# Local attention: mask products in quarters, probabilities normalised before their transpose, value product written transposed

### What is the reference?

```python
q = l2norm(q) * qs; k = l2norm(k) * ksc          # then rotary tables on q and k
jt = concatenate([previous window, own window])   # 128 keys for 64 queries
mask = (it < jb) | (it > jb + w) | (jb == -1)
sim = einsum('bhwie,bhwje->bhwij', bq, bk2) * QK_SCALE
sim = where(mask, -finfo.max, sim)
attn = softmax(sim, -1)
out = einsum('bhwij,bhwje->bhwie', attn, bv2)
return out.transpose(...).reshape(b, n, INNER) @ Wo
```

### What was edited?

The mask is added by four products of 64 x 64 instead of two of 128 x 128: the identity holds 64 columns, and rows, output half and bank differ from quarter to quarter. The exponentials write their sums (`accum_out`), and VectorE divides the probabilities in SBUF before they are transposed. The value product has the values as weights and the probabilities as the moving side, so it comes out as (head dimension, tokens), two groups share one bank, and the transposes OT are gone. The column of ones is gone too. The order of steps changes: PT comes one group later, PV after the first projection of a group, and the extra projections (J 4 and 5) and Y move to the end of a group. The layout of the mask input follows; the code of the mask table and of removed buffers is left out here.

```diff
         def steps(t):
             p, n = t - 1, t + 1
             y = p % 2 == 1
-            seq = [("S", t, 0), ("sq", n, 0), ("max", t, 0), ("PV", p, 3), ("T", t, 2), ("rot", n, 0),
-                   ("exp", t, 0), ("nrm", p, 3)]
+            seq = [("S", t, 0), ("sq", n, 0), ("max", t, 0), ("PT", p, 3), ("copy", p, 3), ("T", t, 2),
+                   ("rot", n, 0), ("exp", t, 0), ("J", n, 1), ("halo", t, 1), ("evict", t, 2), ("PV", p, 3),
+                   ("nrm", t, 0), ("oh", p, 1), ("low", p, 1)]
             seq += [("J", n, 4), ("v", n, 0)] * y
             if FIRST_W <= t < FIRST_W + NWF:
                 seq += [("wh", t, 0), ("wl", t, 0)]
-            seq += [("halo", t, 1), ("evict", t, 2), ("PT", t, 0), ("copy", t, 0), ("J", n, 1)]
-            seq += [("S", t, 1), ("sq", n, 1), ("max", t, 1), ("PV", t, 0), ("T", t, 3), ("OT", p, 1),
-                    ("rot", n, 1), ("exp", t, 1), ("nrm", t, 0), ("evict", t, 3), ("oh", p, 1), ("low", p, 1)]
-            seq += [("J", n, 5), ("v", n, 1)] if y else [("J", n, 4), ("v", n, 0)]
-            seq += [("PT", t, 1), ("copy", t, 1), ("J", n, 2)]
-            seq += [("S", t, 2), ("sq", n, 2), ("max", t, 2), ("PV", t, 1), ("T", n, 0), ("rot", n, 2),
-                    ("exp", t, 2), ("nrm", t, 1), ("evict", n, 0)]
-            seq += [("Y", p, 0), ("yadd", p, 0)] if y else [("J", n, 5), ("v", n, 1)]
-            seq += [("xh", n + 1, 0), ("xl", n + 1, 0), ("PT", t, 2), ("copy", t, 2), ("J", n, 3)]
-            seq += [("S", t, 3), ("sq", n, 3), ("max", t, 3), ("PV", t, 2), ("T", n, 1)]
-            seq += [("Y", p, 1)] * y
-            seq += [("rot", n, 3), ("exp", t, 3), ("nrm", t, 2), ("halo", n, 0), ("evict", n, 1)]
-            seq += [("yadd", p, 1)] * y
-            seq += [("OT", t, 0), ("oh", t, 0), ("low", t, 0), ("PT", t, 3), ("copy", t, 3), ("J", n + 1, 0)]
+            seq += [("S", t, 1), ("sq", n, 1), ("max", t, 1), ("PT", t, 0), ("copy", t, 0), ("T", t, 3),
+                    ("rot", n, 1), ("exp", t, 1), ("J", n, 2), ("evict", t, 3), ("PV", t, 0), ("nrm", t, 1)]
+            seq += [("Y", p, 0), ("yadd", p, 0)] if y else [("J", n, 4), ("v", n, 0)]
+            seq += [("S", t, 2), ("sq", n, 2), ("max", t, 2), ("PT", t, 1), ("copy", t, 1), ("T", n, 0),
+                    ("rot", n, 2), ("exp", t, 2), ("J", n, 3), ("evict", n, 0)]
+            seq += [("Y", p, 1)] * y + [("PV", t, 1), ("nrm", t, 2)] + [("yadd", p, 1)] * y
+            seq += [("oh", t, 0), ("low", t, 0)]
+            seq += [("J", n, 5), ("v", n, 1)] * (not y)
+            seq += [("xh", n + 1, 0), ("xl", n + 1, 0)]
+            seq += [("S", t, 3), ("sq", n, 3), ("max", t, 3), ("PT", t, 2), ("copy", t, 2), ("T", n, 1),
+                    ("rot", n, 3), ("exp", t, 3), ("J", n + 1, 0), ("halo", n, 0), ("evict", n, 1),
+                    ("PV", t, 2), ("nrm", t, 3)]
+            seq += [("J", n, 5), ("v", n, 1)] * y
             return seq
...
-                    for par in range(2):
-                        nc.tensor.matmul(s_ps[:, par, 0:2 * P], W.ident16[:, :], W.mask16[:, int(t % NT == 0)].rearrange("p a n -> p (a n)"),
-                                         start=True, stop=False, skip_group_check=True)
+                    for w in range(2):
+                        kind = int(t % NT == 0 and w == 0)
+                        for par in range(2):
+                            rows = slice(par * LD, (par + 1) * LD)
+                            nc.tensor.matmul(s_ps[w * WIN:(w + 1) * WIN, par, 0:2 * P], W.ident16[rows, :],
+                                             W.mask16[rows, kind].rearrange("p a n -> p (a n)"),
+                                             start=True, stop=False, skip_group_check=True)
...
                 def PT(t, g):
                     n = NGRP * t + g
-                    pe.wait_ge(exp_ok, n + 1)
+                    pe.wait_ge(nrm_ok, n + 1)
...
-                    if n:
-                        pe.wait_ge(nrm_ok, n)
-                    for i in range(GH):
-                        for w, v in enumerate((vm, vt)):
-                            half = slice(w * WIN, (w + 1) * WIN)
-                            last = nc.tensor.matmul(o_ps[half, i * (LD + 1):(i + 1) * (LD + 1)],
-                                                    pT[:, n % 2, i, half], v[:, t % 2, GH * g + i, :],
-                                                    start=True, stop=True)
+                    if g % 2 == 0 and n:
+                        pe.wait_ge(out_ok, n // 2)
+                    for w, v in enumerate((vm, vt)):
+                        half = slice(w * WIN, (w + 1) * WIN)
+                        for i in range(GH):
+                            last = nc.tensor.matmul(
+                                o_ps[(i % 2) * LD:(i % 2 + 1) * LD, 2 * (g % 2) + i // 2, half],
+                                v[:, t % 2, GH * g + i, :], pT[:, n % 2, i, half], start=True, stop=True)
                     last.then_inc(pv_ok, 1)
-
-                def OT(t, half):
...
                         last = nc.scalar.activation(pr[:, n % 2, i, :],
                                                     s_ps[:, i % 2, (i // 2) * P:(i // 2 + 1) * P], ACT.Exp,
-                                                    bias=nb[:, t % 2, h:h + 1])
+                                                    bias=nb[:, t % 2, h:h + 1],
+                                                    accum_out=den[:, t % 2, h:h + 1])
...
                 def normalise(t, g):
                     n, four = NGRP * t + g, slice(GH * g, GH * g + GH)
-                    dve.wait_ge(pv_ok, n + 1)
-                    own(nc.vector.reciprocal(rs[:, t % 2, four], sums()[:, :, LD]))
...
+                    dve.wait_ge(exp_ok, n + 1)
+                    own(nc.vector.reciprocal(rs[:, t % 2, four], den[:, t % 2, four]))
+                    tt(pr[:, n % 2], pr[:, n % 2], bc(rs[:, t % 2, four], 2, [P, GH, P]), ALU.mult
                        ).then_inc(nrm_ok, 1)
```

More of the change, by code:

```diff
@@ L1655, in __init__ @@
         self.qk = sb("qk", [P, 4, LD])
-        self.ident16 = sb("ident16", [P, P], BF16)
+        self.ident16 = sb("ident16", [P, WIN], BF16)
         self.mask16 = sb("mask16", [P, 2, 2, P], BF16)
@@ L1756, in _ @@
                     take_low(nc, W.wa, n, raw[:, n])
-                nc.vector.tensor_copy(W.ident16[:, :], K.ident[:, :])
+                nc.vector.tensor_tensor(W.ident16[:, :], K.ident[:, 0:WIN], K.ident[:, WIN:P], ALU.add)
                 dve.wait_ge(masked, 16)
@@ L1782, in local_attention @@
         kT = sb("kT", [P, PAIRS, KEYS])
-        vt = sb("vt", [P, 2, LH, LD + 1])
-        vm = sb("vm", [P, 2, LH, LD + 1])
+        vt = sb("vt", [P, 2, LH, LD])
+        vm = sb("vm", [P, 2, LH, LD])
         pr = sb("pr", [P, 2, GH, P])
         nb = sb("nb", [P, 2, LH])
+        den = sb("den", [P, 2, LH])
         rs = sb("rs", [P, 2, LH])
         pT = sb("pT", [P, 2, GH, P])
-        o_sb = sb("o_sb", [P, INNER])
         raw = sb("raw", [P, 1, PIECE_COLS])
@@ L1793, in local_attention @@
         proj_ps, s_ps, t_ps = ps("proj_ps", [P, 2, 512]), ps("s_ps", [P, 2, 512]), ps("t_ps", [P, 2, 512])
-        pT_ps, o_ps = ps("pT_ps", [P, GH, P]), ps("o_ps", [P, 512])
-        sums = lambda: o_ps[:, 0:GH * (LD + 1)].rearrange("p (h d) -> p h d", d=LD + 1)
+        pT_ps, o_ps = ps("pT_ps", [P, GH, P]), ps("o_ps", [P, GH, P])
         def steps(t):
@@ L1819, in steps @@
+            seq += [("J", n, 5), ("v", n, 1)] * y
             return seq
         order = [x for t in range(-2, NA + 1) for x in steps(t) if 0 <= x[1] < NA]
-        turns = [x for x in order if x[0] in ("T", "OT", "Y")]
+        turns = [x for x in order if x[0] in ("T", "Y")]
         turn_no = {x: n for n, x in enumerate(turns)}
@@ L1956, in PV @@
                             pe.wait_ge(down_ok, 16 * t)
-                    if n:
-                        pe.wait_ge(nrm_ok, n)
-                    for i in range(GH):
-                        for w, v in enumerate((vm, vt)):
-                            half = slice(w * WIN, (w + 1) * WIN)
-                            last = nc.tensor.matmul(o_ps[half, i * (LD + 1):(i + 1) * (LD + 1)],
-                                                    pT[:, n % 2, i, half], v[:, t % 2, GH * g + i, :],
-                                                    start=True, stop=True)
-                    last.then_inc(pv_ok, 1)
-                def OT(t, half):
[L1968 to L1975, removed]
+                    if g % 2 == 0 and n:
[6 more added lines that the diff above has]
+                                v[:, t % 2, GH * g + i, :], pT[:, n % 2, i, half], start=True, stop=True)
+                    last.then_inc(pv_ok, 1)
                 def Y(t, m):
@@ L1985, in Y @@
                     last.then_inc(turn_ok, 1)
-                follow({"J": J, "T": T, "S": S, "PT": PT, "PV": PV, "OT": OT, "Y": Y})
+                follow({"J": J, "T": T, "S": S, "PT": PT, "PV": PV, "Y": Y})
             @block.scalar
```

(19 more changed lines are left out.)

### Where does the old version spend its time?

One profiled execution on the slowest core, in us unless ns is written; L12 is line 12 of the kernel. 1 busy time (PEld: TensorE's weight loads), 2 busy tenths in 40 slices (PEclk: granted clock), 3 DMA queues, 4 the chain that ended last, 5 costly groups with the idle time before them and its releaser, 6 DMA issues. The chain is left out here.

```text
span 5253.8 us, 83670 instructions
## 1 busy us (share of the span) xinstructions
PE 4269.3 (81%) x30225; PEld 3131.2 (60%) x30228; DVE 3050.1 (58%) x5824; ACT 2471.7 (47%) x5055; POOL 1838.9 (35%) x1408
## 2 busy tenths in 40 slices
PE   7535599998762366899899889988998899899988
PEld 3212287776420133677677767766776677667766
DVE  3554444443659684665566556655665566556655
ACT  1262333332333223565556556654665466546654
POOL 0000033222000000675077507750765076507650
PEclk7677699998875687999999999999999999999999
DMA  0000001110000001110111111111111011101111
GB/s 25 18 0 7 27 34 40 40 40 13 1 16 0 16 0 55 35 36 18 42 32 36 29 33 32 34 31 31 34 32 35 27 34 34 33 27 34 34 33 56
DMA packets 52212, 149.23 MB, mean 28 GB/s; under 512 B 10739, under 2 KB 13006, under 8 KB 47566
## 3 DMA queue, kind: packets, MB, share of 16 engines
q1 hardware_dynamic: 51799, 143.89, 9.7%
HBM read 90.06 MB, written 4.27 MB: 18 GB/s over the span
## 5 line engine op out<-in xcount | busy, mean ns | idle before, releaser
L1893 PE MATMUL la_proj_ps<-layer_wa,la_xs 128*128 128x512 f32 x3456 | 955.3, 413 | 102.5 <-DVE la_xs L2101 97.7
L1893 PEld LDWEIGHTS la_proj_ps<-layer_wa,la_xs 128*128 128x128 f32 x3456 | 616.6, 192 | 218.6 <-DVE la_xs L2101 102.9
L2082 POOL TENSOR_TENSOR la_rot<-la_rot,la_rb 128x512 f32<-128x512 f32 x384 | 494.9, 1289 | 594.8 <-DVE la_rb L2121 594.8
L2085 POOL TENSOR_TENSOR la_rn<-la_norm,la_minus_half 128x8 f32<-128x8 f32 x384 | 644.4, 1678 | 0.0
L2045 ACT ACTIVATE la_pr<-la_s_ps,la_nb 128x128 f32<-128x128 f32 x1536 | 438.0, 368 | 359.6 <-DVE la_nb L2134 359.6
L2134 DVE TENSOR_REDUCE la_nb<-la_s_ps 128x4 f32<-128x512 f32 x384 | 265.4, 691 | 540.8 <-PE la_s_ps L1934 538.8
L2264 PE MATMUL lf_gu<-lf_xh,layer_wf 128*128 128x512 f32 x1152 | 408.7, 417 | 45.5 <-DVE lf_xl L2380 45.5
L2090 POOL TENSOR_TENSOR la_rot<-la_rot,la_rn 128x512 f32<-128x512 f32 x384 | 400.5, 1043 | 30.1
L642 POOL TENSOR_TENSOR moe_hgw<-moe_hg,moe_share 128x512 f32<-128x512 f32 x144 | 190.7, 1324 | 503.9 <-ACT moe_hg L611 492.6
L2002 ACT ACTIVATE la_sq<-la_proj_ps 128x512 f32<-128x512 f32 x384 | 229.7, 598 | 224.0 <-PE la_proj_ps L1893 216.9
L1983 PE MATMUL la_t_ps<-la_oT,layer_wa 128*128 128x256 f32 x2304 | 308.5, 293 | 8.5 <-DVE la_oT L2154 8.5
(11 more groups left out here) (413 smaller groups left out, 9590.6 us busy)
## 6 DMA issues: line engine op xcount, KB each, us to landing
la_vm<-la_vt SPq DMA_DIRECT2D x186, 260.0 KB, 2.9
lf_raw<-in_l_wqkv SPq DMA_DIRECT2D x72, 256.0 KB, 2.6
moe_raw<-in_moe_w SPq DMA_DIRECT2D x9, 1536.0 KB, 7.5
la_raw<-in_l_w SPq DMA_DIRECT2D x54, 256.0 KB, 2.6
moe_share<-expert_weights SPq DMA_DIRECT2D x9, 1024.0 KB, 4.8
layer_tabs<-in_rotary SPq DMA_DIRECT2D x7, 1024.0 KB, 4.8
lf_raw<-in_l_wo SPq DMA_DIRECT2D x24, 256.0 KB, 2.9
first_raw<-in_l_wqkv SPq DMA_DIRECT2D x3, 1024.0 KB, 4.8
```

The costliest lines, as they stand in the source:

```text
L1893: last = nc.tensor.matmul(proj_ps[:, n % 2], xs[p][:, t % 2, c, :], W.wq(q, c, first, 512), start=(c == 0 and k == 0), stop=(c == C - 1 an ...
L2082: nc.gpsimd.tensor_tensor(part, part, rb[:, j % 2], ALU.add).then_inc(sum_ok, 1)
L2085: nc.gpsimd.tensor_tensor(dst, norm2[:, t % 2, j, :], minus_half[:, :], ALU.pow).then_inc(pow_ok, 1)
```

### How fast was the old version?

| | before |
|---|---|
| median of 3 runs | 5246.32 us |
| profiled execution | 5255.58 us (span 5253.8 us) |
| busy over the span | PE 81%, PE weight loads 60%, DVE 58%, ACT 47%, POOL 35% |
| busy at 3200 to 3300 us, inside an attention stage | PE 97.3%, weight loads 77.3%, DVE 69.7%, ACT 66.0%, POOL 69.7% |
| granted TensorE clock in that stretch | 1.00 of full speed |

### What did the forecast say?

TensorE, about 97% busy in the six local attention stages, was taken as the bound. About 230 us gained against 250 us of new waiting, +20 less a few us at each stage's end, gave 5245 us, range 5130 to 5330.

### Did it help?

Run time went up by 6.0%.

The changed kernel takes 5567.31 us (median of 4 runs, 5564.95 to 5577.23) against 5253.3 us of the kernel before beside it: a ratio of 1.0602, 95% interval 1.0573 to 1.0631, 314 us more. The profiled execution took 5565.91 us.

A forecast was written before the change was run, and what follows sets the result against it.

The forecast's parts named there:

- 192 waits of 1.3 us: First projections of four groups in eight wait on TensorE for their own group's rotation to free the bank: 250 us lost.
- gain and loss nearly cancel: In the six local attention stages, about 230 us leave TensorE's path and 250 us of waiting come in: +20 us.
- 69 us for the mask in quarters: Mask products on TensorE run side by side as quarters, 0.14 us instead of 0.32 us in 384 groups: 69 us less.
- 90 us for the transposes of the output: Output transposes leave TensorE's path, 0.47 us a turn over 192 turns: 90 us less.
- 71 us of waiting for exponentials: Probability transposes on TensorE come a group later, so their 71 us of waiting for exponentials ends.
- VectorE and ScalarE have room: VectorE (69% busy) and ScalarE (66%) can take the wider normalisation and the sums of the exponentials.
- The forecast's way to slower: Array shape changes around the moved value products cost another 0.2 us a group, about 5325 us; chance of slower 0.32.

### Why was the prediction wrong?

The forecast was no change (5245 us, at most 5330); the kernel took 5567 us, 6% more.

**The main cause, forecast in kind and too small.** The new order lets the first projection of about half the groups ask for a bank of PSUM (the memory that TensorE writes to) whose last reader is the rotation of its own group, and VectorE starts that rotation only behind the maxima of the group's scores. In the old order as many projections needed their own group's rotation, but another projection and probability transposes stood ahead of them. The forecast gave 192 waits of 1.3 us, 250 us. The trace has 226 with 333.9 us, 1.48 us each. With this wait alone taken away (the rotation reading the squares in SBUF, every step in its place) the kernel took 5281 us instead of 5567 us; with the extra projections put first it took 5262 us. So the wait makes some 290 of the 314 us.

**A term that was missing: the clock.** The sum held TensorE at full speed. With the waits, the granted clock in the attention stages fell from 1.00 to 0.95, and 96 us of clock were missing there, 8 us with the wait taken away. The account of that step closes: 334 us of idle time on the rotation went, 134 us of other waits came (transposes on the normalised probabilities 80, masks on copies 37, q/k transposes 11, tokens 6), and 88 us of clock came back: 288 us, against 286 us measured.

**The step that failed: "gain and loss nearly cancel".** The gain was set at 230 us, made of 69 us for the mask in quarters, 90 us for the transposes of the output and 71 us of waiting for exponentials, as if everything taken from TensorE shortened the kernel. It did not. With the wait taken away the kernel should have been 230 us faster than before; it was 22 us slower (5281 us, and 5259 us of the kernel before beside it).
- The mask was mis-sized: 69 us in the forecast, 48 us alone in the kernel before (5203 us). The quarters overlap well, but the gap ahead of the mask grew from 0.28 to 0.37 us.
- The transposes of the output did go, 89 us of weight loads. But the value products moved behind a projection, where 113 us of gaps stand ahead of them (57 us before), and the probability transposes moved behind the scores, with 36 us of gaps (no such gap before): 92 us that were left out of the sum. Against them, a projection now stands right ahead of only half of the masks, whose gaps came to 67 us in the new order and to 135 us in the old one with quarters. So the gaps of the whole order are only some 25 us more than with the quarters alone, and they are not where the gain went: putting the extra projections first as well took 78 us of them away, and the time fell by 17 us (5281 to 5264 us).
- The probability transposes' wait, 71 us in the forecast, ended only as long as the larger wait hid it. Without that one they wait 90 us for the multiplication on VectorE (20 us in the run with the extra projections first, where 69 us of the larger wait were left), and the masks wait 56 us for ScalarE's copies, which stand behind the longer exponentials; before the change they waited for none.

So "VectorE and ScalarE have room" was wrong as well: busy shares of 69% and 66% do not tell how the order makes the engines wait. With the extra projections first VectorE is at 80%, with the rotation reading SBUF, where its products take longer, at 86%. Leaving the multiplication out gave back only 35 us (5262 to 5227 us), so its load is not most of it. Where TensorE's time stands with the rotation reading SBUF can be added up from the first weight load of each kind of product to that of the next, over the six stages: mask and scores take 62 us less than before the change and the transposes of the output 80 us less, but the value products 58 us more, the projections 26, the probability transposes 26, the output products 22 and the q/k transposes 19, about nothing in all. This says where the gain was paid back; which wait or gap causes each part was read from traces and not run alone, and stays open.

**The forecast's way to slower**, changes of array shape at 0.2 us a group beside the wait, 5325 us, was not the main thing. The gaps around the moved value products and probability transposes did come to 92 us, 0.24 us a group, but the masks gave 68 us of them back.

### What carries over to other kernels?

When a list of steps is reordered, check for every double buffer which step frees it and how far that step now stands ahead of the one that asks: here four projections in eight groups had always needed the rotation of their own group, with another projection and probability transposes ahead of them; the new order put them first, at 1.5 us each time. A gain on the busiest engine counts only as far as its next wait; sum the waits that come up behind the one you remove, and the shape changes that a moved product brings. Of the whole change, the mask in quarters is worth keeping by itself (5203 us, 0.9% less than before).

### What did the hardware show that was not expected?

- The clock. In the changed kernel TensorE ran at the lower level for stretches behind longer waits: six products of a projection took 1.98 us for 1.64 us. Yet the kernel with the rotation ahead of the maxima had the clock at 1.00 in its stages with TensorE just as little busy (86%). What the engine did before the clock fell tells them apart: of 57 stretches at the lower level in the stages of the changed kernel, 56 begin as, or within 2 us after, an idle stretch of 1.8 to 2.8 us ends, of which there are 77. With the rotation ahead of the maxima the waits are shorter, 1.6 us at most but for one of 1.85 us at the end of each of the six stages, and the clock fell behind these six alone. This is what the two traces show and no rule; no run changed the length of the waits alone.
- VectorE and GpSimd can slow each other, but not whenever they overlap. The multiplication of 128 x 512 probabilities, both inputs in SBUF, takes 0.69 us apart from GpSimd's work, and GpSimd's power (`la_rn`, for the normalisation of queries and keys) 1.65 us. In the changed kernel (the first three rows below) 360 of the 384 multiplications run across the end of GpSimd's sum (`la_rot` with `la_rb`) and the start of its power; they take 1.00 us, and the power 2.10 us. With the rotation ahead of the maxima (the last two rows) 360 of them run inside the power, and neither takes longer.

```profile
3304.06 1.29 POOL L2072 TENSOR_TENSOR la_rot<-la_rot,la_rb 128x512 f32<-128x512 f32 x1 [1.15 <-DVE la_rb L2111]
...
3304.90 1.00 DVE L2133 TENSOR_TENSOR la_pr<-la_pr,la_rs 128x512 f32<-128x512 f32 x1
3305.31 2.10 POOL L2075 TENSOR_TENSOR la_rn<-la_norm,la_minus_half 128x8 f32<-128x8 f32 x1
...
3302.97 1.65 POOL L2075 TENSOR_TENSOR la_rn<-la_norm,la_minus_half 128x8 f32<-128x8 f32 x1
...
3303.89 0.69 DVE L2136 TENSOR_TENSOR la_pr<-la_pr,la_rs 128x512 f32<-128x512 f32 x1
```

The Trainium skill, "SBUF — State Buffer", SBUF: two separate sides, says that a VectorE operation with two SBUF inputs and a GpSimd operation that reads SBUF share a port pair, which the one that starts first holds for its whole instruction. The changed kernel agrees with that in kind; the multiplications inside the power, at 0.69 us, do not, and here the measurement decides.

- With the rotation reading SBUF instead of PSUM its first product went from 0.68 to 0.83 us.
- The sums of the exponentials (`accum_out`) add an instruction of 0.21 us to each of 1536 exponentials; as they overlap, four exponentials last 1.5 us instead of 1.14 us.
